# Recommender tower: C layers in 64x64 quarters of the array, C of the next tile placed in front of the z stage of this one with two C buffers, linear terms on ScalarE

**Profile.** The page is one execution under the profiler, slowest core; times in us unless marked ns, Lnnn a source line. Parts: engine busy times, 40 slices in busy tenths (PEclk is TensorE's granted clock), DMA queues, the critical chain, the costliest instruction groups (busy, mean ns, idle before and its releaser), DMA issues.

```text
span 293.0 us, 6152 instructions
## 1 busy us (share of the span) xinstructions
PE 258.0 (88%) x2313; PEld 221.3 (76%) x2313; DVE 165.7 (57%) x697; ACT 148.9 (51%) x242; POOL 179.6 (61%) x182
## 2 busy tenths in 40 slices
PE   0099999895058999999999999999999999999997
PEld 0043334495058998999899899989998998999895
DVE  0398746999999997963467255907390936000000
ACT  8603326696024188238706832880595178238703
POOL 5777777777877377777777777777777760000000
PEclk9999999999558999999999999999999999999999
DMA  5893010032031004312600430061044004201400
GB/s 91 227 265 123 13 15 12 13 69 47 9 97 16 4 16 112 91 13 60 145 13 16 100 102 13 17 168 28 12 90 111 13 13 105 70 0 39 135 0 1
DMA packets 28965, 18.19 MB, mean 62 GB/s; under 512 B 4108, under 2 KB 27520, under 8 KB 28949
## 3 DMA queue, kind: packets, MB, share of 16 engines
q1 hardware_dynamic: 23316, 15.08, 19.4%
q0 software_dynamic: 5632, 2.89, 6.5%
HBM read 12.84 MB, written 5.12 MB: 61 GB/s over the span
## 4 chain that ended last, share of the span: by engine, by line
PE 73%; DVE 12%; ACT 8%; DMA 3%; issue 2%; SPq 1%; DVEq 0%
PE pZ L667 21%; PE pC2a L661 10%; ACT CS L555 7%; PE pX L671 5%; PE pC1b L651 4%; PE pC1a L651 4%; PE pC1b L671 4%; DMA cols<-in_vectors 3%; PE pY L635 3%; PE pZ L635 3%; PE pY L714 3%; PE pC1c L651 3%; PE pX L714 2%; PE pC2b L661 2%; DVE P L486 2%
## 5 line engine op out<-in xcount | busy, mean ns | idle before, releaser
L344 POOL DMA_INDIRECT E<-in_tbl,ids_now x132 | 133.8, 1014 | 45.3 <-issue 39.9
L344 POOL DMA_INDIRECT E<-in_tbl,ids_all x44 | 45.1, 1024 | 15.1 <-issue 13.1
L667 PE MATMUL pZ<-CS,arena 124*128 124x128 f32 x416 | 48.6, 277 | 0.0
L667 PEld LDWEIGHTS pZ<-CS,arena 124*128 124x128 f32 x416 | 47.1, 192 | 1.0
L555 ACT COPY CS<-pC2a 124x432 f32<-124x432 f32 x32 | 29.0, 906 | 9.6 <-PE pC2a L661 9.6
L486 DVE TENSOR_TENSOR P<-XT 128x32 f32<-128x32 f32 (+6 forms) x104 | 33.3, 394 | 0.1
L486 DVE TENSOR_TENSOR arena<-arena 128x32 f32<-128x32 f32 (+6 forms) x104 | 33.2, 392 | 0.1
L563 ACT ACTIVATE arena<-pC1a,kb 128x128 f32<-128x128 f32 x8 | 2.9, 367 | 58.1 <-PE pC1a L667 58.1
L555 ACT COPY CS<-pC2b 124x432 f32<-124x432 f32 x32 | 29.1, 910 | 0.0
L382 DVE TENSOR_SCALAR P<-CS,row_no 125x1024 f32<-125x1024 int16 x32 | 22.1, 750 | 3.6 <-issue 3.6
L469 DVE STREAM_TRANSPOSE arena<-E 128x320 f32<-128x320 f32 (+1 forms) x12 | 7.5, 626 | 28.8 <-DMA E<-in_tbl,ids_now 28.6
(11 more groups left out here) (109 smaller groups left out, 470.7 us busy)
## 6 DMA issues: line engine op xcount, KB each, us to landing
packed<-CS SPq DMA_DIRECT2D x8, 510.0 KB
arena<-packed SPq DMA_DIRECT2D x8, 448.0 KB
E<-in_tbl,ids_now POOLq DMA_INDIRECT x132, 2.5
A<-in_w_top SPq DMA_DIRECT2D x2, 512.0 KB
CS<-in_hot_ids SPq DMA_DIRECT2D x4, 250.0 KB
W2T<-in_cw SPq DMA_DIRECT2D x2, 448.0 KB, 14.4
W2T<-in_cw SPq DMA_DIRECT2D x2, 384.0 KB, 11.8
E<-in_tbl,ids_all POOLq DMA_INDIRECT x44, 3.6
```

The source lines that it names most:

```text
L344: nc.gpsimd.indirect_dma_start(out=E[:, s, f - HOT, :], out_offset=None, in_=tables[f], in_offset=bass.IndirectOffsetOnAxis(ap=i.bitcast(U ...
L667: return nc.tensor.matmul(Z[d], TW[0:moving.shape[0], slot, :], moving, **flags)
```

**Old kernel.**

| | before |
|---|---|
| time, median of 3 runs | 294.42 us (293.91 to 295.39) |
| profiled execution, its own time | 294.85 us |
| span of its profile | 293.0 us |
| TensorE matmul (PE) busy | 258.0 us (88%) |
| TensorE weight load (PEld) busy | 221.3 us (76%) |
| VectorE (DVE) busy | 165.7 us (57%) |
| ScalarE (ACT) busy | 148.9 us (51%) |
| GpSimd (POOL) busy | 179.6 us (61%) |
| chain that ended last, share of PE / DVE / ACT | 73% / 12% / 8% |

**Computes.**

```python
e = stack([tbl_f[ids[:, f]] for f in range(26)], axis=1)          # (1024, 26, 32)
x1 = einsum('bik,bjk,hij->bhk', e, e, W1) + b1[None, :, None]      # h = 128
x2 = einsum('bik,bjk,hij->bhk', x1, e, W2) + b2[None, :, None]
z = sum(concatenate([x1, x2], axis=1), axis=-1)                    # (1024, 256)
h = concatenate([z, dense_ctx], axis=1)                            # (1024, 272)
h = maximum(h @ W_top1 + b_top1, 0.0)                              # 512
h = maximum(h @ W_top2 + b_top2, 0.0)                              # 256
y = h @ W_top3                                                     # (1024, 1)
```

**Patch.** The C matmuls are split in four: for each sample index the upper and lower 64 partitions of P and BD are multiplied apart (they hold different samples), into different PSUM banks, and the columns of P are split in two halves, into the upper and lower 64 partitions of a bank. BD so holds two samples side by side instead of four. The halves of the second layer overlap by some rows, so its rows grow from 124 to 128 less a gap that the folded weights repeat. A bank now takes eight sample indices of two samples each. The five C banks are used in turn by both layers, z and the first MLP layer have places in the other three banks. There are two CS buffers, and Tc is laid into the second. C of tile t+1 stands in front of z of tile t on TensorE and on ScalarE, the second MLP layer of tile t-1 between the layers of C and the last between C and z. The repack of tile t is issued once z of tile t-1 has ended. At the start the 51 small copies of the linear terms move from VectorE, ahead of the fold, to ScalarE, between the copies of M; the first six one-hots are made ahead of the W1 sums and wait for the row numbers alone, and TensorE takes eight one-hot steps instead of six ahead of the first M matmul.

```diff
@@ -66,6 +65,19 @@
 G2_ROWS = G2_PAIRS + 1
 ROW = [sum(v - first(v) + 1 for v in range(y) if group(v) == group(y)) for y in range(F)]
 PCOLS = G1_ROWS + G2_ROWS
+
+C1_HALF = G1_ROWS // 2
+assert G1_ROWS == 2 * C1_HALF and C1_HALF <= 64 < 64 + C1_HALF
+C1_SINGLES = 64 + G1_PAIRS - C1_HALF
+C1_ROWS = 64 + C1_HALF
+SECOND = 19
+LOW_HALF = ROW[SECOND]
+C2_GAP = 64 - LOW_HALF
+assert 0 <= C2_GAP and G2_ROWS - LOW_HALF == 64
+C2_PAIRS = G2_PAIRS + C2_GAP
+C2_ROWS = G2_ROWS + C2_GAP
+CROW = [r + (C2_GAP if y >= SECOND else 0) for y, r in enumerate(ROW)]
+SPAN = 8
 L2 = F + 1
 L1 = F - T + 1
...
-        BD = [sb("BD0", [128, NB, Q, L2])[:], sb("BD1", [128, NB, Q, L2])[:]]
+        BD = [sb("BD0", [128, NB, 2, L2])[:], sb("BD1", [128, NB, 2, L2])[:]]
         XT = [sb("XT0", [128, NB, F])[:], cut("XT", "p (i f) -> p i f", f=F)]
-        CS = sb("CS", [128, CSLOTS, TILE])
-        Tc = sb("Tc", [128, SLOTS, H])[:]
+        CS_EVEN = sb("CS_EVEN", [128, CSLOTS, TILE])
+        CS_ODD = sb("CS_ODD", [128, CSLOTS, TILE])
+        Tc = CS_ODD[:, 0:SLOTS, :]
+        CS = [CS_EVEN, CS_ODD]
...
-        pC2 = [bank("pC2a"), bank("pC2b")]
-        pC1 = [bank("pC1a"), bank("pC1b"), bank("pC1c")]
-
-
+        pC = [bank(f"pC{b}") for b in range(5)]
         pX, pY, pZ = bank("pX"), bank("pY"), bank("pZ")
 
-        Z = [pC1[0][:, 0:TILE], pZ[:, 0:TILE]]
-        H1 = [pX, pX, pC1[1], pC1[1]]
+        Z = [pY[:, 2 * TILE:3 * TILE], pZ[:, 0:TILE]]
+        H1 = [pX[:, 0:TILE], pX[:, TILE:2 * TILE], pZ[:, 0:TILE], pZ[:, TILE:2 * TILE]]
         H2 = [pY[:, 0:TILE], pX[:, 0:TILE]]
         Y_ROW = pY[0:1, TILE:2 * TILE]
 
-        def c_bank(banks, j):
-            return banks[j % len(banks)]
-
-        def before(banks, j):
-
-            return len(banks) if j >= len(banks) else QUADS + j - max(i for i in range(QUADS) if i % len(banks) == j)
+
+        GROUPS = 2 * QUADS
+
+        def c_bank(u):
+            return pC[u % len(pC)]
+
+        def emptied_before(t, u):
+
+            if u >= len(pC):
+                return GROUPS * t + u - len(pC) + 1
+            return GROUPS * (t - 1) + max(v for v in range(GROUPS) if v % len(pC) == u) + 1
...
-            def repack(t, begin=False):
-
-
-                sp.wait_ge(c1_out, QUADS * (t + 1))
-                sp.dma_start(packed.rearrange("(l r) b -> r l b", r=G1_PAIRS),
-                             CS[0:G1_PAIRS, C1_AT:C1_AT + L1 - 1, :]).then_inc(g_stored, 16)
+            def repack(t, s, begin=False):
+
+
+                if begin:
+                    sp.wait_ge(c_out, GROUPS * t + QUADS)
+                else:
+                    sp.wait_ge(z_psum, 2 * t)
+                pairs = packed.rearrange("(l r) b -> r l b", r=G1_PAIRS)
+                ones = crossed[NBF * A:N_CROSS]
+                sp.dma_start(pairs[0:C1_HALF], CS[s][0:C1_HALF, C1_AT:C1_AT + L1 - 1, :]).then_inc(g_stored, 16)
+                sp.dma_start(pairs[C1_HALF:G1_PAIRS], CS[s][64:C1_SINGLES, C1_AT:C1_AT + L1 - 1, :]
+                             ).then_inc(g_stored, 16)
                 sp.dma_start(crossed[0:NBF * A].rearrange("(l r) b -> r l b", r=A),
-                             CS[G1_PAIRS:G1_ROWS, C1_AT + A - T:C1_AT + L1 - 1, :]).then_inc(g_stored, 16)
...
+
+            def one_hot(lo, hi):
+
+                for k in range(lo, hi):
+                    o, c = divmod(k, HOT_CHUNKS)
+                    if c == 0:
+                        dve.wait_ge(hot_ids_loaded[o], 16)
+                    if k >= HOT_BUFFERS:
+                        dve.wait_ge(hot_used, k - HOT_BUFFERS + 1)
+                    if k % 2 == 0:
+                        nc.vector.memset(hot_gap[:, k // 2:k // 2 + 1], 0.0)
+                    nc.vector.tensor_scalar(ONE_HOT[:, k % HOT_BUFFERS], IDS_HOT[:, o], row_no[:, c:c + 1], None,
+                                            ALU.is_equal).then_inc(hot_made, 1)
...
@@ -543,19 +559,28 @@
                                               src[:, 0:len(g) * H].rearrange("p (s h) -> p s h", h=H))
                     last.then_inc(pre_out, 1)
 
-            def tile(t):
-
+            def linear_terms(y):
+
+
+                for u, v in parts(first(y), y + 1):
+                    r = CROW[y] + u - first(y) + (0 if group(y) == 2 else ONES1_AT)
+                    nc.scalar.copy(Tc[:, ONES2 if group(y) == 2 else S_PACK - 1, r:r + v - u],
+                                   W1s[:, at(u, y):at(v - 1, y) + 1:step_i(u)]).then_inc(linear_out, 1)
+                for u, v in parts(0, A) if y >= A else []:
+                    r = A * ((y - A) % CROSS) + u
+                    nc.scalar.copy(Tc[:, S_CROSS + (y - A) // CROSS, r:r + v - u],
+                                   W1s[:, at(u, y):at(v - 1, y) + 1:step_i(u)]).then_inc(linear_out, 1)
+
+            def evict(t, s, layer):
+
+                at_l, n_l, rows = ((C1_AT, L1, C1_ROWS), (0, L2, C2_ROWS))[layer - 1]
+                by_sample = CS[s][0:rows, at_l:at_l + n_l, :].rearrange("p l (i r q) -> p r i q l", r=2, q=Q // 2)
                 for j in range(QUADS):
-                    act.wait_ge(c1_done, QUADS * t + j + 1)
-                    nc.scalar.copy(CS[0:G1_ROWS, C1_AT:CSLOTS, Q * QUAD * j:Q * QUAD * (j + 1)].rearrange("p l b -> p b l"),
-                                   c_bank(pC1, j)[0:G1_ROWS, 0:QUAD * Q * L1].rearrange("p (b l) -> p b l", l=L1)
-                                   ).then_inc(c1_out, 1)
-                for j in range(QUADS):
-                    act.wait_ge(c2_done, QUADS * t + j + 1)
-                    nc.scalar.copy(CS[0:G2_ROWS, 0:L2, Q * QUAD * j:Q * QUAD * (j + 1)].rearrange("p l b -> p b l"),
-                                   c_bank(pC2, j)[0:G2_ROWS, 0:QUAD * Q * L2].rearrange("p (b l) -> p b l", l=L2)
-                                   ).then_inc(c2_out, 1)
-
+                    u = QUADS * (layer - 1) + j
+                    act.wait_ge(c_done, GROUPS * t + u + 1)
+                    nc.scalar.copy(by_sample[:, j % 2, SPAN * (j // 2):SPAN * (j // 2 + 1)],
+                                   c_bank(u)[0:rows, 0:2 * SPAN * n_l].rearrange("p (i q l) -> p i q l", q=Q // 2, l=n_l)
+                                   ).then_inc(c_out, 1)
 
             def z_rows(t):
...
@@ -582,27 +607,45 @@
                 nc.scalar.copy(Y[:, bass.ds(t * TILE, TILE)].rearrange("p (q i) -> p i q", q=Q),
                                Y_ROW.rearrange("p (i q) -> p i q", q=Q)).then_inc(y_out, 1)
 
-            def z_and_mlp(t):
+            def steady(t, s):
+
+                evict(t + 1, s, 1)
+                mlp2(t - 1)
+                evict(t + 1, s, 2)
+                mlp3(t - 1)
                 z_rows(t)
                 mlp1(t)
-                mlp2(t)
-
-            empty(0, 6)
+
+            def m_and_linear(lo, hi):
+                for l in range(lo, hi):
+                    empty(l, l + 1)
+                    if l == 0:
+                        act.wait_ge(cleared, 3)
+                    if l >= 2:
+                        linear_terms(l - 2)
+
+            m_and_linear(0, HOT_LAST[0])
             empty_hot(0)
-            empty(6, 13)
+            m_and_linear(HOT_LAST[0], HOT_LAST[1])
             empty_hot(1)
-            empty(13, N_PREP1)
-            tile(0)
+            m_and_linear(HOT_LAST[1], N_PREP1)
+            linear_terms(F - 2)
+            linear_terms(F - 1)
+            evict(0, 0, 1)
+            evict(0, 0, 2)
             empty(N_PREP1, N_PREP)
-            z_and_mlp(0)
-            tile(1)
-            mlp3(0)
-            z_and_mlp(1)
-            with act.Fori(1, NPAIR) as n:
+            z_rows(0)
+            mlp1(0)
+            evict(1, 1, 1)
+            evict(1, 1, 2)
+            with act.Fori(0, NPAIR - 1) as n:
                 for s in range(2):
-                    tile(2 * n + s)
-                    mlp3(2 * n + s - 1)
-                    z_and_mlp(2 * n + s)
+                    steady(2 * n + s + 1, s)
+            mlp2(NT - 2)
+            mlp3(NT - 2)
+            z_rows(NT - 1)
+            mlp1(NT - 1)
+            mlp2(NT - 1)
             mlp3(NT - 1)
 
         @block.tensor
...
@@ -638,51 +682,50 @@
                             start=(c == 0), stop=(c == HOT_CHUNKS - 1))
                     mm.then_inc(hot_used, 1)
 
-            def tile(n, s, begin):
-                t = 2 * n + s
-                pe.wait_ge(bd_ready, t + 1)
-
-
+            def cube(t, s, layer, begin=False):
+
+                ready, at_l, n_l = ((bd_ready, T, L1), (p_ready, 0, L2))[layer - 1]
+                halves = (((0, C1_HALF), (C1_HALF, G1_ROWS)),
+                          ((G1_ROWS, G1_ROWS + 64), (G1_ROWS + LOW_HALF, PCOLS)))[layer - 1]
+                pe.wait_ge(ready, t + 1)
                 for i in range(NB):
-                    j = i // QUAD
-                    if i % QUAD == 0 and not (begin and s == 0 and j < len(pC1)):
-                        pe.wait_ge(c1_out, QUADS * t + j + 1 - before(pC1, j))
-                    at1 = Q * L1 * (i % QUAD)
```

(175 more changed lines are left out.)

13 lines of the change are left out of this document (6 added, 7 removed).

**Outcome.** Run time went up by 26.2%.

The changed kernel takes 372.5 us (median of 4 runs, 370.42 to 376.23) against 294.44 us before. The ratio is 1.262 (95% interval 1.253 to 1.272): slower by 26%. The ratio leaves out the run of 376.23 us, in which the granted clock was lower (0.849 of full speed, against 0.862 to 0.870 in the other three). The profiled execution took 370.42 us, its span is 368.3 us.

The account below looks back on a forecast made before the run. TensorE bounds the kernel at 26.4 us a tile, then GpSimd's gathers at 27.5. Last products near 242 us, then C 7, z and MLP 13.9, waits 1.5, last z to end 16.4: 281, with waits 282.5, 284 us measured; range 278 to 293.

Parts of the forecast that it names:

- the full gain of the quarters: C stage on TensorE: overlapping matmuls of half the rows and columns, four at a time, take 7 to 10 us, not 12.4.
- The rival that was named: TensorE can't start C's short records faster than about 33 ns: C stage 17 us, about 320 us; slower overall 0.12.
- GpSimd's wait for VectorE: Start of the kernel: linear terms leave VectorE, one-hots start earlier, GpSimd loses its 5.1 us wait; last products near 242 us.
- The forecast of 24 us for TensorE: Tile loop: with C of the next tile ahead of z, ScalarE's copies run beside z; TensorE could take about 24 us.
- The gathers: GpSimd in the tile loop: 22 gathers a tile at 1.25 us each, 27.5 us a tile, become the bound.

**Why the prediction was wrong.**

The prediction was 284 us, the kernel takes 372.5 us.

**Main cause, and the first step that failed: two stores that each run on about one DMA engine.** The forecast left the repack (the trip of part of CS through HBM) out of its sum, as if it cost what it had cost before. But the change cut its large store of 60 rows into 37 and 23. From the first store to the first load the repack then took 27.1 us instead of 5.3, and TensorE stood still in the middle of z for 48.0 us in seven tiles, waiting for it. Cutting the store so in the old kernel, with no other part of the change, takes that kernel from 294.8 to 420.5 us (one run). Cutting the changed kernel's stores into 32, 5, 16 and 7 rows instead takes it from 372.5 to 317.5 us, and z no longer waits in the loop. During the 37-row store and the 23-row store the DMA queue moved 20 to 24 GB/s and used 7.2% of 16 engines, where the 60-row store of the kernel before came with 60.1%. The Trainium skill says why, in "DMA: Bandwidth & Descriptors", section "Why a DMA increments its semaphore by 16 and not by 1": a DMA is spread over the largest number of engines, up to 16, that divides the size of the slowest dimension on both sides, so 60 rows get 15 and a prime above 16 gets one. The trace agrees for 37 and 23, with its 7.2%, where one engine of 16 is 6.25%; that 60 rows used exactly 15, and the pieces of 5 and 7 rows 5 and 7, is not shown by the rows here.

The wait in front of the repack adds to it. With the store and the loads on one chain with z (the repack starts when z of the tile before ends, and z of this tile can't end before the loads are back), a tile takes as long as both together: 27.1 us from the first store to the first load (287.31 to 314.36), 4.8 until z goes on (319.12), and 4.7 us of z, 36.5 us from one repack to the next (323.79). With the slow stores issued before that wait, the kernel took 349.8 us in its one run, 23 us less. This is the smaller of the two effects. With the stores of 32, 5, 16 and 7 rows and the wait left in, z was kept waiting no longer. Nor is the new order as a whole to blame: the same two slow stores bring the old order to 420.5 us and the new one to 372.5.

**Second step that failed: the C stage was taken to be quicker by the full gain of the quarters.** The forecast was 7 to 10 us of TensorE for the C stage, instead of 12.4 us. The four quarters do overlap, as forecast: the records follow each other every 13.4 ns in the first layer (256 in 3.43 us) and every 16.7 to 20.1 ns in the second (124 in 2.07, 126 in 2.53 us). For 256 records of each layer that would be 7.7 to 8.6 us a tile, inside the forecast. But TensorE pauses between them. In the changed kernel with stores of 32, 5, 16 and 7 rows it stood still in the C stage 27 times for 40.6 us in all, 5.1 us a tile, with no semaphore to wait for, and the instruction queue moved 46 packets of 16 KB where the kernel before needed 10. The C stage so took 11.1 to 17.0 us in the four tiles from 175 to 284 us, up to 2.9 us of pause ahead of it not counted (the two longer ones, of 16.0 and 17.0 us, in part at the lower clock), and a tile 31 us instead of 26.4. With the columns of P left whole on top of those stores, so half as many C matmuls on the same banks and as many ScalarE copies, the pauses of the matmuls were gone, the packets fell to 14, the C stage took 11.5 us (4.4 and 7.1 us for its layers), and the time went from 317.5 us (313.8 to 321.6) to 300.9 us (295.3 to 303.3). So what the quarters gain is lost again to pauses that fit the fetching of their instructions.

The Trainium skill, "Runtime: NRT & Kernel Launch", section "Instruction fetch mechanics", has TensorE's instruction memory at 128 KiB, 2048 instructions, refilled in blocks of 16 KiB, that is 256 instructions. The trace agrees with the block: many of the runs between the pauses have 124 to 128 matmul records with as many weight loads. It is in keeping with the size, too. A tile has 246 matmul records in the kernel before, 374 with the columns whole and 630 with quarters; with the loads, the loop over two tiles has about 984, 1496 and 2520. With 984 no instruction packet moved after 184 us, with 1496 none from 184 to 263 us, and with 2520 four to six moved in every 26 us. So the loop that no longer stays lies above 1496 records; any limit between 1496 and 2520 would fit as well. The Trainium skill also calls the crossing of a block "mostly hidden" there; here that held for some (256 matmul records of the first layer, 512 instructions with their loads, ran in 3.43 us with no pause), and 27 times it did not, at 1.5 us in the mean and 2.9 at most, where 124 to 126 matmul records with their loads are done in 2.1 to 2.5 us.

**The rival that was named had the wrong mechanism.** It had TensorE unable to start short records faster than 33 ns each, which would make 31 us a tile and 320 us in all. TensorE started them every 13 to 20 ns between the pauses. With the stores of 32, 5, 16 and 7 rows the kernel took 31 us a tile and 317.5 us, so both numbers came out, but by way of pauses and so by luck.

**What held.** GpSimd's wait for VectorE fell from 5.1 to 1.0 us as forecast, though the last gather ended only 1.7 us earlier (239.0 instead of 240.7 us). With those stores and half as many C matmuls, where neither the stores nor the pauses hold it, a tile took 25.8 us in the loop, against 26.4 us before, both at the full clock, so nothing shows that the new order does harm in the loop. The forecast of 24 us for TensorE was not reached.

**What did not.** The gathers, forecast as the new bound at 27.5 us a tile, did not set the pace: a tile took less than that in the last variant (25.8 us), and in the changed kernel TensorE works for another 129 us (239.0 to 368.3 us) after the last gather.

**What stays open.** The variant with half as many C matmuls changed two things at once, the number of instructions and the splitting by columns; that the pauses come from the fetch is argued from the vanished pauses together with the packet counts, and no run kept the quarters with a loop short enough to stay. That variant's run with the highest granted clock (0.936) took 295.3 us, level with the 294.7 us of the kernel before; its other three (0.904 to 0.914) took 300.8 to 303.3 us. Why the clock differs was not measured, nor what the quarters would bring if the loop did fit.

**What to carry to other kernels.**

When a change alters the number of rows of a DMA, look at its divisors up to 16 first: 60 rows and 37 + 23 rows carry the same bytes, and differ by 126 us in the kernel before. When it multiplies the instructions of a fast engine, count those in the loop body: TensorE's pauses labelled "issue" (40.6 us here) and a risen packet count of the instruction queue (46 instead of 10) were the sign. In a forecast, price every stage that the diff touches, also those that were off the critical path.

**What the runs showed of the hardware.**

- A store of 37 rows of 17 runs of 512 bytes (314.5 KB) held back the DMA behind it for 12.7 to 13.3 us, and its queue moved 20 to 23 GB/s; the cost appears on the issue row of the DMA behind it, while its own issue row has 0.23 us.
- Matmul records on quarters of the array (64 rows, 37 or 64 columns) overlap: 192 to 259 ns for a record, and one every 13.4 to 20.1 ns between pauses. Those on halves (64 rows) with 124 columns came every 55.8 ns (128 in 7.14 us).
- With 2520 matmul and load records in the loop body TensorE stopped in the C stage 27 times, for up to 2.9 us, and instruction packets went on in every round; with 1496 the matmuls had no such stops, and no instruction packets moved from 184 to 263 us.
- After TensorE had stood still for 8.03 us its granted clock was 0.50, the lower of its two levels (1.2 GHz), and 16 matmul records of z took 3.62 us instead of 1.95 us.
